# Dense mixture: rescheduling the side jobs around the matmul units, with other PSUM banks for them

## The diff under test

It leaves the computation as it is. (1) The unit numbers of nearly all side jobs change. Slot norm and slot transposes move from units 30 to 46 to units 17 to 33; the second step's routing moves some three to four units earlier; the jobs of `start` are spread to up to unit 60 and stand a unit or more behind what they read. (2) The slot transposes and the second step's logits use bank 0, and the first step's spreads all use bank 1. The waits follow from that. (3) `sum_decays`, `norms` and `weigh_decays` of `DeltaStart` are cut into two or three methods each, which the mixture puts at different units; the later stage calls the pieces one behind the other (the sums of squares too), in the old order. (4) VectorE's `weigh` and GpSimd's `accumulate` of an expert are placed by tables.

```diff
@@ DeltaStart @@
         self.nc.tensor.matmul(self.bank["decays"][:, 4:8], self.below, self.la, ...).then_inc(self.s["dec_ps"], 1)
+
+    def sum_between(self, pe):
         pe.wait_ge(self.s["G"], 1)
...
         v.tensor_tensor(self.kk, self.k, self.k, ALU.mult).then_inc(s["step"], 1)
+
+    def sum_squares(self, dve):
...
         v.tensor_tensor(self.w, self.dec[:, 4:8], self.beta, ALU.mult).then_inc(s["scales"], 1)
+    def weigh_between(self, dve):        # DT * beta
...
+    def mask_between(self, dve):         # LT = DT * above
@@ dense_mixture: where things stand @@
-        TURN, COPY = (None, 24), (None, 25)
-        LOGITS, CENTRE, EXPS, WEIGHTS, ROWS = ((1, 25), (2, 26), (3, 27), (4, 28), (8, 32))
-        SPREAD = (range(9, 25, 2), range(33, 41))
-        SLOTS_MEAN, SLOTS_ROOT, SLOTS_NORM, TURN_SLOTS = 30, 32, 34, 41
-
-        OUT, ADD, ROOT, NORM = 7, 8, 10, 14
-        SPLIT = {... enumerate((4, 8, 14, 19)) ...}
+        TURN, COPY = (None, 20), (None, 21)
+        LOGITS, CENTRE, EXPS, WEIGHTS, ROWS = ((1, 22), (2, 23), (3, 24), (4, 25), (9, 30))
+        SPREAD = ((10, 11, 13, 17, 18, 23, 27, 29), range(31, 39))
+        SLOTS_MEAN, SLOTS_ROOT, SLOTS_NORM = (17, 19), (17, 19), (19, 26)
+        TURN_SLOTS, COPY_SLOTS, SCALE_SLOTS, SPLIT_SLOTS = (24, 27), (25, 28), (29, 30), (31, 33)
+
+        OUT, ADD, VARIANCE, ROOT, NORM = 7, 8, 13, 13, 15
+        SPLIT = {... enumerate((4, 7, 12, 20)) ...}
-        WEIGH = FC0 + LAG + 2
-        NEXT = UNITS + WEIGH + 2                  # 43
+        WEIGH = {10 if e == 0 else FC0 * e + FC0 + LAG + 1: e for e in range(STEPS * E0 - 2)}
+        ACCUMULATE = {FC0 * e + FC0 + LAG + 1: e for e in range(1, STEPS * E0 - 2)}
+        TURN_OUT, ADD_OUT, ROOT_OUT, SHIFT_OUT, NEXT = 38, 39, 39, 41, 42
+        logits_bank = banks[1], banks[0]
+        def spread_bank(i, e):
+            return banks[e % 2] if i else banks[1]
@@ TensorE @@
-                        pe.wait_ge(s["cwb"], E0)          # turn(1)
+                        pe.wait_ge(s["cwT"], 1)
...
-                    pe.wait_ge(s["cwb"], STEPS * E0)      # turn_slots
-                    pe.wait_ge(s["sen"], STEPS)
+                    pe.wait_ge(s["ctr"], STEPS)
+                    pe.wait_ge(s["sen"], half + 1)
...
+                    if i:                                 # turn_weights
+                        pe.wait_ge(s["seTh"], 2)
...
-                    if m == NEXT + 8:
+                    if m == NEXT + 9:
                         start.sum_decays(pe)
-                    if m == NEXT + 11:
+                    if m == NEXT + 10:
+                        start.sum_between(pe)
+                    if m == NEXT + 13:
                         start.turn_keys(pe)
-                    if m == NEXT + 12:
+                    if m == NEXT + 15:
                         start.products(pe)
-                    if m == NEXT + 14:
+                    if m == NEXT + 17:
                         start.turn_lower(pe)
@@ ScalarE @@
-                    if m == NEXT + 9:
+                    if m == NEXT + 11:
                         start.decays(act)
-                    if m == NEXT + 12:
+                    if m == NEXT + 14:
                         start.copy_keys(act)
@@ VectorE @@
+                    if m == NEXT + 6:
+                        start.sum_squares(dve)
-                    if m == NEXT + 7:
+                    if m == NEXT + 8:
                         start.log_decays(dve)
-                    if m == NEXT + 10:
+                    if m == NEXT + 12:
                         start.normalise_keys(dve)
                         start.weigh_decays(dve)
                     if m == NEXT + 13:
+                        start.weigh_between(dve)
+                    if m == NEXT + 14:
+                        start.mask_between(dve)
+                    if m == NEXT + 16:
                         start.lower(dve)
-                    if m == NEXT + 14:
+                    if m == NEXT + 17:
                         start.first_inverse_turned(dve, v)
-                    if m == NEXT + 15:
+                    if m == NEXT + 18:
                         start.first_inverse(dve)
```

More of the change, by code:

```diff
@@ L405, in norms @@
         v.tensor_tensor(self.kk, self.k, self.k, ALU.mult).then_inc(s["step"], 1)
+    def sum_squares(self, dve):
+        v, s = self.nc.vector, self.s
         dve.wait_ge(s["step"], 2)
@@ L428, in weigh_decays @@
         v.tensor_tensor(self.w, self.dec[:, 4:8], self.beta, ALU.mult).then_inc(s["scales"], 1)
-        dve.wait_ge(s["DT"], 1)
-        v.tensor_tensor(tile3(self.DT), tile3(self.DT), along(self.beta), ALU.mult).then_inc(s["step"], 1)
+    def weigh_between(self, dve):
+        dve.wait_ge(self.s["DT"], 1)
+        self.nc.vector.tensor_tensor(tile3(self.DT), tile3(self.DT), along(self.beta), ALU.mult).then_inc(self.s["step"], 1)
+    def mask_between(self, dve):
+        v, s = self.nc.vector, self.s
         dve.wait_ge(s["step"], 5)
@@ L823, in dense_mixture @@
         s = {n: sem(n) for n in names.split()}
-        TURN, COPY = (None, 24), (None, 25)
-        LOGITS, CENTRE, EXPS, WEIGHTS, ROWS = ((1, 25), (2, 26), (3, 27), (4, 28), (8, 32))
-        SPREAD = (range(9, 25, 2), range(33, 41))
-        SLOTS_MEAN, SLOTS_ROOT, SLOTS_NORM, TURN_SLOTS = 30, 32, 34, 41
-        OUT, ADD, ROOT, NORM = 7, 8, 10, 14
-        SPLIT = {LATE_EXPERTS[k] * 3 + n: m + n for k, m in enumerate((4, 8, 14, 19)) for n in range(3)}
+        TURN, COPY = (None, 20), (None, 21)
[4 more added lines that the diff above has]
+        OUT, ADD, VARIANCE, ROOT, NORM = 7, 8, 13, 13, 15
+        SPLIT = {LATE_EXPERTS[k] * 3 + n: m + n for k, m in enumerate((4, 7, 12, 20)) for n in range(3)}
         B, this_norm, slot_norm, staging = left["group"], left["norm"], left["slot_norm"], left["staging"]
-        WEIGH = FC0 + LAG + 2
-        NEXT = UNITS + WEIGH + 2
+        WEIGH = {10 if e == 0 else FC0 * e + FC0 + LAG + 1: e for e in range(STEPS * E0 - 2)}
+        ACCUMULATE = {FC0 * e + FC0 + LAG + 1: e for e in range(1, STEPS * E0 - 2)}
+        TURN_OUT, ADD_OUT, ROOT_OUT, SHIFT_OUT, NEXT = 38, 39, 39, 41, 42
         later_loads = 16 * (1 + len(LATER))
         gate_bank, up_bank, down_bank = banks[2:4], banks[4:6], banks[6:8]
+        logits_bank = banks[1], banks[0]
+        def spread_bank(i, e):
+            return banks[e % 2] if i else banks[1]
         ALL = STEPS * UNITS
@@ L866, in turn_slots @@
                         at = (half * SCH // 2 + t) * P
-                        last = nc.tensor.transpose(banks[1][:, t * P:(t + 1) * P], se[:, at:at + P], cst(const, 0))
+                        last = nc.tensor.transpose(banks[0][:, t * P:(t + 1) * P], se[:, at:at + P], cst(const, 0))
                     last.then_inc(s["sT_ps"], 1)
@@ L873, in logits @@
                     for t in range(TPI):
-                        last = product(nc, banks[1][:, t * 2 * E0:(t + 1) * 2 * E0], cut(xT[i], slice(t * P, (t + 1) * P)), cut(wr2, slice(None)))
+                        last = product(nc, logits_bank[i][:, t * 2 * E0:(t + 1) * 2 * E0], cut(xT[i], slice(t * P, (t + 1) * P)), cut(wr2, slice(None)))
                     last.then_inc(s["lg_ps"], 1)
@@ L885, in spread @@
                     pe.wait_ge(s["cwT"], i + 1)
-                    if e >= 2:
-                        pe.wait_ge(s["cwb"], i * E0 + e - 1)
-                    if i == 0 and e == 1:
+                    if i == 0:
                         pe.wait_ge(s["x1"], 1)
-                    mm(banks[e % 2][:, :], sel[:, e * P:(e + 1) * P], cwT[:, :], start=True, stop=True).then_inc(s["cwb_ps"], 1)
+                        if e:
+                            pe.wait_ge(s["cwb"], e)
+                    elif e:
+                        pe.wait_ge(s["cwb"], E0 + e - 1)
+                    mm(spread_bank(i, e)[:, :], sel[:, e * P:(e + 1) * P], cwT[:, :], start=True, stop=True).then_inc(s["cwb_ps"], 1)
                 def routing(m):
@@ L896, in routing @@
                     for half in range(2):
-                        if m == TURN_SLOTS + 2 * half:
+                        if m == TURN_SLOTS[half]:
                             turn_slots(half)
@@ L949, in next_stage @@
                 def next_stage(m):
-                    if m == NEXT + 1:
-                        pe.wait_ge(s["seTh"], 2)
+                    if m == NEXT:
+                        pe.wait_ge(s["cwb"], STEPS * E0)
                         pe.wait_ge(s["xn_next"], 1)
@@ L980, in _ @@
                     routing(m)
-                    if m == NEXT - 2:
+                    if m == TURN_OUT:
+                        pe.wait_ge(s["cwb"], STEPS * E0 - 1)
                         turn_out(0, banks[0])
@@ L1019, in copy_slots @@
                     act.wait_ge(s["sT_ps"], half + 1)
-                    nc.scalar.activation(se[:, at], banks[1][:, :], ACT.Identity, bias=bias, scale=gain).then_inc(s["seTh"], 1)
```

(54 more changed lines are left out.)

## What the kernel has to compute

```python
x = x + _L0_attn_ref(_layernorm(x))      # gated linear recurrence
x = x + _L0_ffn_ref(_layernorm(x))       # dense mixture: the stage that changes
x = x + _L1_attn_ref(_layernorm(x))      # delta rule; its preparation starts in the mixture
x = x + _L1_ffn_ref(_layernorm(x))       # soft mixture over 16 x 64 slots

def _L0_ffn_ref(x, w_router, w_gating, w_gate, w_up, w_down):   # H 128, E 8, F 512
    router_probs = softmax(einsum('bsh,he->bse', x, w_router))
    gate_weights = softmax(einsum('bsh,he->bse', x, w_gating) / 0.1)
    g = einsum('bsh,ehf->ebsf', x, w_gate)
    u = einsum('bsh,ehf->ebsf', x, w_up)
    expert_out = einsum('ebsf,efh->ebsh', silu(g) * u, w_down)
    cw = router_probs * gate_weights
    cw = cw / (sum(cw, -1) + 1e-09)
    return einsum('ebsh,bse->bsh', expert_out, cw)
```

## The kernel as it stood

| what | value |
|---|---|
| time, median of 3 runs | 410.62 us (409.35 to 411.19) |
| time of the profiled execution | 410.51 us |
| its span (first to last instruction, core 4, the slowest) | 409.0 us |
| spans of the 8 cores | 403.1 to 409.0 us |
| PE busy | 363.6 us, 89% of the span |
| DVE busy | 267.0 us, 65% |
| ACT busy | 220.4 us, 54% |
| POOL busy | 195.5 us, 48% |
| first and last silu of the mixture start at | 54.7 and 217.1 us |

### Its profile

How to read it: one execution, slowest core, us unless ns; L and a number is a source line. 1 busy time by engine, 2 the same in 40 slices (tenths; PEclk the granted TensorE clock), 3 DMA queues, 4 the chain that set the end, 5 groups by cost and what they waited for, 6 DMA issues and landing times. The chain is left out here.

```text
span 409.0 us, 6161 instructions; the slowest of 8 cores (403.1 to 409.0 us)
## 1 busy us (share of the span) xinstructions
PE 363.6 (89%) x2106; PEld 284.5 (70%) x2106; DVE 267.0 (65%) x619; ACT 220.4 (54%) x452; POOL 195.5 (48%) x230
## 2 busy tenths in 40 slices
PE   6998869899989889898799768997889998999983
PEld 2334357777768668676587766996767775999983
DVE  5597468896847635566676576555767877554645
ACT  3786668478647496797254421012347677544320
POOL 2260455486867575654584543401315666554400
PEclk9998989999999999999899968999899999899997
DMA  6896050000000000000000298000030000000001
GB/s 154 216 258 179 2 154 0 2 0 2 1 1 2 0 0 2 1 1 2 0 0 2 68 303 243 4 2 0 0 106 2 0 2 0 2 3 0 2 2 51
DMA packets 18926, 18.07 MB, mean 44 GB/s; under 512 B 2704, under 2 KB 15344, under 8 KB 18768
## 3 DMA queue, kind: packets, MB, share of 16 engines
q1 hardware_dynamic: 18752, 17.62, 15.5%
q10 hardware_dynamic: 144, 0.07, 0.1%
HBM read 17.15 MB, written 0.52 MB: 43 GB/s over the span
## 5 line engine op out<-in xcount | busy, mean ns | idle before, releaser
L1081 POOL TENSOR_TENSOR m_hT_low<-m_hs,m_hT_high 128x512 fp32r<-128x512 f32 x63 | 84.7, 1352 | 50.3 <-ACT m_hT_high L1007 50.0
L1216 DVE TENSOR_TENSOR m_hs<-m_hs,bank 128x512 f32<-128x512 f32 x64 | 43.6, 683 | 52.9 <-ACT m_hs L1001 32.6
L1007 ACT CAST m_hT_high<-m_hs 128x512 fp32r<-128x512 f32 x64 | 39.6, 618 | 19.6 <-DVE m_hs L1216 17.3
L1001 ACT ACTIVATE m_hs<-bank 128x512 f32<-128x512 f32 x64 | 38.4, 600 | 21.7 <-PE bank L134 21.4
L2014 ACT ACTIVATE second_work<-bank,kept_bg 128x256 f32<-128x256 f32 x32 | 13.4, 471 | 27.2 <-PE bank L134 27.2
L2269 DVE SCALAR_TENSOR_TENSOR second_work<-bank,kept_bu,second_work 128x256 f32<-128x256 f32 x32 | 14.0, 479 | 19.0 <-ACT second_work L2014 18.8
L936 PE MATMUL bank<-m_hT_high,down_high 128*128 128x512 f32 x64 | 25.5, 398 | 0.2 <-DVE m_hT_low L1284 0.2
L938 PE MATMUL bank<-m_hT_high,down_low 128*128 128x512 f32 x64 | 25.2, 394 | 0.0
L937 PE MATMUL bank<-m_hT_low,down_high 128*128 128x512 f32 x64 | 25.2, 394 | 0.0
L1089 POOL TENSOR_TENSOR stage<-stage,products 128x512 f32<-128x512 f32 x12 | 16.3, 1359 | 5.4 <-DVE products L1224 5.2
L132 PE MATMUL bank<-m_xT_high,up_high 128*128 128x512 f32 x32 | 15.4, 480 | 3.2 <-ACT spread L476 3.2
(11 more groups left out here) (540 smaller groups left out, 1121.5 us busy)
## 6 DMA issues: line engine op xcount, KB each, us to landing
stage<-in_w_gate_dram SPq DMA_DIRECT2D x8, 256.0 KB, 4.2
stage<-in_w_up_dram SPq DMA_DIRECT2D x8, 256.0 KB, 4.6
stage<-in_w_down_dram SPq DMA_DIRECT2D x8, 256.0 KB, 6.6
wg<-in_Wg_dram SPq DMA_DIRECT2D x1, 2048.0 KB, 11.2
wu<-in_Wu_dram SPq DMA_DIRECT2D x1, 2048.0 KB, 20.7
second_work<-in_bd_dram SPq DMA_DIRECT2D x1, 1024.0 KB, 4.8
const<-in_const_dram SPq DMA_DIRECT2D x1, 704.0 KB, 7.0
X<-in_x_dram SPq DMA_DIRECT2D x2, 256.0 KB, 4.8
```

The lines of the kernel that those rows point to most:

```text
L1001: nc.scalar.activation(hs[m % DEPTH][:, :], gate_bank[m % 2][:, :], ACT.Silu).then_inc(s["silu"], 1)
L1007: nc.scalar.copy(hT[m % DEPTH][0][:, :], hu[m % DEPTH]).then_inc(s["hh"], 1)
L1081: nc.gpsimd.tensor_tensor(hT[m % DEPTH][1][:, :], hu[m % DEPTH], hT[m % DEPTH][0][:, :].bitcast(F32), ALU.subtract).then_inc(s["h"], 1)
L1216: v.tensor_tensor(hu[m % DEPTH], hs[m % DEPTH][:, :], up_bank[m % 2][:, :], ALU.mult).then_inc(s["hu"], 1)
```

## On the chip

The kernel now needs 2.4% less time.

The changed kernel takes 400.26 us (median of 5 runs), the kernel before 411.19 us in the same comparison. The ratio is 0.9759 (95% interval 0.9721 to 0.9796): 9.9 us less, between 8.4 and 11.5 us. Forecast were 402.3 us, 8.3 us less. The two medians are 10.9 us apart and not 9.9 us, because ratios here are taken without the executions in which some cores of the chip were held at a lower clock than the others (the two longest were 429.8 us before and 409.22 us after).

The account below looks back on a forecast made before the run. TensorE was taken to set the mixture's pace. Longest waits 5.9, other waits 2.6 and clock 1.0, less 1.2 us of new waits, gave 8.3 us: 410.6 - 8.3 = 402.3 us, range 398.5 to 408.5 us.

Parts of the forecast that it names:

- TensorE sets the pace of the mixture: Mixture, 70 to 222 us: TensorE is busy 140.83 of 152.00 us and idles in some ten short waits.
- At most 11.2 us of waits and 1.7 us of clock: Mixture: upper limit of the gain, TensorE's idle time plus work lost to the lowered clock, 12.9 us together.
- The three longest waits: TensorE waiting for the second step's logits' copy, slot copies and turned keys' copy: 1.39, 1.86, 2.64 us; 5.9 us nearly whole.
- the other 5.3 us: TensorE's remaining short waits in the mixture, of which half was expected back, entered as 2.6 us.
- 1.2 us of new waits: Mixture: loss expected because the first step's output is turned three units sooner, close behind GpSimd's last accumulation.
- 1 us of clock: Mixture: expected gain from the clock, which had 0.86 granted over 12 us, about 1.7 us of work.
- VectorE's block: Several preparation jobs in one VectorE unit, last whole multiplication 1.79 us, delaying the turned keys' copy; cut into three.
- the missing unit: Mixture: side jobs stood in TensorE's order before their input arrived; the change puts a unit between producer and consumer.
- The other side: Crowded middle units: ScalarE and VectorE fall behind, 14 us new waits against 12 saved, 412.5 us; slower had chance 0.06.

## Looking back

### Why the prediction was right, and what it sized too small

The main cause of the measured outcome: in the mixture TensorE no longer stands still in its in-order program for side jobs whose input isn't ready, and its clock no longer falls behind such waits. From the recurrence's output product to the last silu the cores took 144.0 us before and 132.7 us after (means of eight), 11.3 us less. From 70 us to the end of the mixture TensorE idled 9.8 us before and 2.4 us after, and the clock took 3.2 us before and nothing after (means of eight): 7.4 + 3.2 = 10.6 us of the 11.3 us. The other 0.7 us is in neither sum, and its cause is open.

- *TensorE sets the pace of the mixture, and a wait counts in full.* Right, and more than that. With the second step's router logits put one unit nearer to the copy that they read, the wait was 1.77 us, and the same stretch grew by 4.4 us.
- *At most 11.2 us of waits and 1.7 us of clock can come back.* Right for the core from which it was read (core 4): its idle time fell to 2.7 us and its clock to no loss, 8.5 + 1.7 = 10.2 us of these 12.9 us.
- *The three longest waits go nearly whole, 5.9 us.* Right: none of 1.39, 1.86 and 2.64 us is in the traces after.
- *Half of the other 5.3 us goes.* Too small. At their places the profiled core of the changed kernel shows only that for the normalised keys, 0.51 us (0.29 us before), and one of 0.19 us for the last down product (0.20 us before).
- *1.2 us of new waits, because the first step's output is turned close behind GpSimd's accumulation.* The size was near, the place wrong. No wait stands at that turn. The new wait is 0.86 us at 107.34 us on the profiled core, for a product with up that VectorE made behind the statistics of the slots, which were moved there. The seven other cores, whose clock was higher ahead of it, also wait 0.2 to 0.8 us for the copy of the turned routing weights.
- *1 us of clock.* This is the term that was mis-sized: 3.2 us came back as the mean of eight cores. The prediction read it from one core, which lost 1.7 us, all behind the longest wait; six of the eight lost 3.4 us or more, behind waits earlier in the mixture. With the preparation put back alone, the clock of 162 to 192 us was 0.94, behind a wait of 1.14 us.
- *What VectorE's block and the missing unit are worth.* Both were named as causes. Putting the preparation of the next stage back alone cost 4.7 us in that stretch, changing it alone saved 5.2 us; the rest of the change has the other 6.1 to 6.6 us. With only VectorE's pieces put together again it was 1.6 us: by difference most of the preparation's gain is distance, less is size. A detail was misread: the multiplication of 1.79 us was not the block's last, one of 0.69 us followed it at 197.48 us.
- *The other side*, that slot norm, late splits and routing in the middle units would put VectorE and ScalarE behind by more than is gained, shows as the 0.86 us above and no more. (Its time, 2 us over 410.6 us, would be 412.6 us and not 412.5 us.)

The whole, 8.3 us forecast, was 9.9 us (8.4 to 11.5 us). Of waits 7.3 us net were forecast, and 7.4 us measured as the mean of eight cores. That they meet is in part luck: on the core from which they were forecast it was 8.5 us, and six of the others, those that lost more to the clock, idled less before the change (7.9 to 10.1 us). Of the 2.3 us by which the forecast fell short of the mean core's gain in waits and clock, 2.2 us are the clock's. Between 9.9 us in the time and the 11.2 us by which the mean span of the eight fell (405.7 to 394.4 us) there is no difference beyond the interval.

What stays open is the share of the banks. Slots and the second step's logits in another bank than the first step's spreads are meant to let them run amid those spreads; new units with the old banks were not tried. Banks, the placement of slots and routing, and the tables of weighing and accumulating are known only together.

### What to carry to other kernels

Where engines run fixed in-order programs, put at least one unit between the engine that makes a side job's input and the engine that reads it, on every engine of the chain, and cut a side job that is longer than a unit: its cost is that the main work stands behind it. Price a wait of TensorE by the clock behind it as well: here 1.8 us of wait, ahead of the second step's router logits, cost 4.4 us. What that clock is worth is tested by filling the wait with small matmuls that nobody reads: with 32 of them in it, 2.6 us of the 4.4 us came back. Read waits and clock on all cores, and not on the slowest alone: the core that the forecast went by was one of the two that had lost the least to the clock.

### What the runs showed that was not expected

A wait of TensorE well under 2 us, 1.77 us with the 12 router matmuls of 16 columns behind it, took the clock from 2.4 to 1.2 GHz on all eight cores: on five for some 7 us (0.91 over 40 us), on three for about half of that (0.96). The same matmuls without a wait ahead of them left it at 1.00 on all cores of the changed kernel, and with the wait filled at 1.00 as well. With a wait of 1.39 to 1.40 us there, in the kernel before with only the preparation of the next stage changed, the clock fell on two of eight cores (0.96), and not on the other six. The Trainium skill (TensorE: Matmul & The Clock Gate, HAM oscillation — how this bites in real kernels) describes long idle gaps for which matmuls wait for data and which bring the low clock back each time; this case shows the same with a gap of 1.77 us between an engine's other work.

A clock that falls also hides waits. Before, core 0 had a clock of 0.96 from 150 to 190 us and core 4 one of 1.00, and from the recurrence's output product to the last silu they took 144.4 and 144.2 us. Core 0 lost 3.4 us to the clock and idled 10.0 us, core 4 lost 1.7 us and idled 11.2 us. On core 0 the clock fell ahead of the key products, and its wait there was 1.59 us, where core 4 waited 2.64 us:

```profile
202.43 1.16 PE L341 MATMUL bank<-spread 128*128 128x128 f32 x8 [1.59 <-ACT spread L382]
```

This fits the reading that the other engines catch up while TensorE is slow, so that the next wait is shorter. Idle time and clock are therefore to be added core by core, and not the worst of each.
